# The projection moved into the one block that holds the attention and the experts, with the clearing of semaphores ahead of it

## The edit

`project` returns its five engine programs as a stage, which run first in the third block; the block of its own, with the barrier behind it, is gone. The clearing of semaphores and its barrier now stand between `prepare` and that block. TensorE waits for all sums of values before it writes the second pair of scores of the first sequence (banks 5 and 6). The projection's tiles share memory with tiles of the causal attention, so that one's clearing on VectorE (`clear_vector`) now stands behind the first attention. Several steps of one engine that each had a counter of their own now share one, and TensorE's top-1 scores wait for the last of those steps (`hot_s`) where they waited for the second (`tie_s`).

```diff
-        def project():
+        def project(own):
...
-            with ExitStack() as own, nc.Block() as block:
...
-                @block.sync
-                def _(sp):
+            def on_sync(sp):
...
+            stage = Stage(on_sync, on_tensor, on_scalar, on_vector, on_gpsimd)
+            stage.v_sum = v_sum
+            return stage
...
                     pe.wait_ge(max_s, earlier(n * PAIRS + u - (n < AHEAD)))
+                    if not causal and n == 0 and u == 1:
+                        pe.wait_ge(leader.v_sum, 2 * NG)
                     s_pair = score_banks(n, u)
...
             def score(pe, g):
                 pe.wait_ge(kept, g.n + 1)
-                pe.wait_ge(tie_s, earlier(g.n))
+                pe.wait_ge(hot_s, earlier(g.n))
...
-                dve.tensor_reduce(top[p][:], view, AX_X, ALU.max).then_inc(top_s, 1)
-                dve.wait_ge(top_s, g.n + 1)
+                dve.tensor_reduce(top[p][:], view, AX_X, ALU.max).then_inc(chain_s, 1)
+                dve.wait_ge(chain_s, 4 * g.n + 1)
...
         prepare()
-        project()
         clear_semaphores()
         with ExitStack() as own:
             tiles = attention_tiles(own)
+            with ExitStack() as its:
+                projected = project(its)
             after = Stage(None, None, None, None, None)
-            cross = attention(0, own, tiles, follower=after)
+            cross = attention(0, own, tiles, leader=projected, follower=after)
...
                 def _(sp):
+                    projected.sync(sp)
                     cross.sync(sp)
...
                 def _(dve):
+                    projected.vector(dve)
+                    cross.vector(dve)
                     causal.clear_vector(dve)
-                    cross.vector(dve)
                     top1.vector(dve)
```

More of the change, by code:

```diff
@@ L352, in row_rstd @@
             pool.wait_ge(ln.mv_s, g.n + 1)
-            pool.tensor_tensor(ln.veps[g.p][:], ln.mv[g.p][:, :, 1], epsilon[:], ALU.add).then_inc(ln.veps_s, 1)
+            pool.tensor_tensor(ln.veps[g.p][:], ln.mv[g.p][:, :, 1], epsilon[:], ALU.add).then_inc(ln.power_s, 1)
             pool.wait_ge(ln.xn_s, earlier(g.n - 1))
             pool.tensor_tensor(ln.minus[g.p][:], ln.mv[g.p][:, :, 0], minus_one[:], ALU.mult)
-            pool.wait_ge(ln.veps_s, g.n + 1)
-            pool.tensor_tensor(ln.rstd[g.p][:], ln.veps[g.p][:], minus_half[:], ALU.pow).then_inc(ln.rstd_s, 1)
-            pool.wait_ge(ln.rstd_s, g.n + 1)
+            pool.wait_ge(ln.power_s, 2 * g.n + 1)
+            pool.tensor_tensor(ln.rstd[g.p][:], ln.veps[g.p][:], minus_half[:], ALU.pow).then_inc(ln.power_s, 1)
+            pool.wait_ge(ln.power_s, 2 * g.n + 2)
             pool.tensor_tensor(ln.shift[g.p][:], ln.minus[g.p][:], ln.rstd[g.p][:], ALU.mult).then_inc(ln.shift_s, 1)
@@ L373, in __init__ @@
                 self.xn = two("xn", [128, G, D])
-                self.stats_s, self.mv_s, self.veps_s, self.rstd_s, self.shift_s, self.xn_s = (
-                    sem(f"{name}_{k}") for k in ("stats", "mv", "veps", "rstd", "shift", "xn"))
+                self.stats_s, self.mv_s, self.power_s, self.shift_s, self.xn_s = (
+                    sem(f"{name}_{k}") for k in ("stats", "mv", "power", "shift", "xn"))
         def rows(x, g):
             return x[bass.ds(g.n * G, G)].rearrange("b t d -> t b d")
-        def project():
+        def project(own):
             KEYS = 2
@@ L388, in project @@
             kq_out = [[sem(f"pj_kq_out{p}{i}") for i in range(3)] for p in range(2)]
-            with ExitStack() as own, nc.Block() as block:
[L390 to L404, removed]
-                @block.sync
-                def _(sp):
[L408 to L441, removed]
-                        for t in range(G):
[L443 to L515, removed]
-                    def stats(g):
-                        dve.wait_ge(x_in[g.p], g.turn * 16 + 16)
-                        row_stats(dve, g, x_of(g), ln)
-                    def rests(g):
-                        for i, (_, b, _) in enumerate(items):
-                            dve.wait_ge(part0, g.n * 3 + i + 1)
-                            dve.wait_ge(part2, earlier((g.n - 1) * 3 + i + 1))
-                            dve.scalar_tensor_tensor(out=rest[i][:], in0=kq_bank[i][:], scalar=b[:],
-                                                     in1=part(g, i, 0), op0=ALU.add, op1=ALU.subtract
-                                                     ).then_inc(rest0, 1)
-                    def keep_values(g):
-                        for l in range(2):
-                            dve.wait_ge(v_ps, g.n * 2 + l + 1)
-                            dve.tensor_tensor(
-                                values[l][:, g.n * G:(g.n + 1) * G, :, 0:DH],
-                                v_bank[l][:].rearrange("t (b h d) -> t b h d", b=G, d=DH),
-                                bv[l][:].unsqueeze(1).broadcast_to([128, G, D]).rearrange("t b (h d) -> t b h d", d=DH),
-                                ALU.add).then_inc(v_sum, 1)
-                    for g in (FIRST, FIRST.after()):
-                        stats(g)
-                    for n in range(NG):
-                        g = Group(n // 2, n % 2)
-                        if n + 2 < NG:
-                            stats(g.after().after())
-                        rests(g)
-                        keep_values(g)
-                @block.gpsimd
-                def _(pool):
-                    def cut(g, i):
-                        pool.wait_ge(part1, g.n * 3 + i + 1)
-                        pool.wait_ge(kq_out[g.p][i], earlier(g.turn * STORED))
-                        pool.tensor_tensor(part(g, i, 2), rest[i][:], part(g, i, 1), ALU.subtract
-                                           ).then_inc(part2, 1)
-                    def bias(g):
-                        pool.wait_ge(ln.xn_s, g.n + 1)
-                        pool.tensor_tensor(x_of(g), x_of(g), bo[0][:].unsqueeze(1).broadcast_to([128, G, D]), ALU.add)
-                    row_rstd(pool, FIRST, ln)
-                    row_rstd(pool, FIRST.after(), ln)
-                    for n in range(NG):
-                        g = Group(n // 2, n % 2)
-                        if n + 2 < NG:
-                            row_rstd(pool, g.after().after(), ln)
-                        for i in range(3):
-                            cut(g, i)
-                        bias(g)
@@ new lines, in project @@
+            two = lambda k, shape, dt=F32: [sb(f"pj_{k}{p}", shape, dt, own) for p in range(2)]
+            ln = Norm("pj_ln", own)
+            c_g, c_t, x_t = two("c", [128, G, D]), two("ct", [128, GT]), two("xt", [128, GT])
+            parts = [[sb(f"pj_parts{p}{i}", [128, 3, GT], BF16, own) for i in range(3)] for p in range(2)]
+            rest = [sb(f"pj_rest{i}", [128, GT], to=own) for i in range(3)]
+            ct_bank, xt_bank, kq_bank, v_bank = bank[0], bank[1], bank[2:5], bank[5:7]
@@ new lines, in project, with x_of, part, load @@
+            items = [(wk[0], bk[0], k_parts[0]), (wk[1], bk[1], k_parts[1]), (wq[0], bq[0], q_parts)]
+            def x_of(g):
+                return x_res[:, g.n * G:(g.n + 1) * G, :]
+            def part(g, i, k):
+                return parts[g.p][i][:, 2 - k if i < KEYS else k, :]
+            def on_sync(sp):
+                def load(g):
+                    sp.wait_ge(c_turned, earlier(g.n - 1))
+                    sp.dma_start(c_g[g.p][:], rows(a["ctx_1024"], g)).then_inc(c_in[g.p], 16)
+                    sp.wait_ge(ln.stats_s, earlier(g.n - 1))
+                    sp.dma_start(x_of(g), rows(a["x"], g)).then_inc(x_in[g.p], 16)
+                def store(g):
+                    for i, (_, _, to) in enumerate(items):
+                        sp.wait_ge(part2, g.n * 3 + i + 1)
+                        store_parts(sp, to[g.n], parts[g.p][i], kq_out[g.p][i])
+                def early(g):
+                    for i, side in ((0, "k"), (2, "q")):
+                        sp.wait_ge(kq_out[g % 2][i], STORED * (g // 2 + 1))
+                        load_side(sp, 0, g, side, early_in[0])
+                load(FIRST)
+                load(FIRST.after())
+                load(FIRST.after().after())
+                for n in range(NG):
+                    if n + 3 < NG:
+                        load(Group((n + 3) // 2, (n + 3) % 2))
+                    store(Group(n // 2, n % 2))
+                    if n >= 2 and n - 2 < QK_BUFS:
+                        early(n - 2)
+                for s in kq_out[0] + kq_out[1]:
+                    sp.wait_ge(s, STORED * (NG // 2))
@@ new lines, in on_tensor, with turn, products, body @@
+            def on_tensor(pe):
+                def turn(g):
+                    pe.wait_ge(c_in[g.p], g.turn * 16 + 16)
+                    pe.wait_ge(c_kept, earlier(g.n))
+                    for t in range(G):
+                        mm = pe.transpose(ct_bank[:, t * T:(t + 1) * T], c_g[g.p][:, t, :], ident[:])
```

(151 more changed lines are left out.)

## What the kernel has to compute

```python
x = x + attention0(layernorm(x), ctx, ctx)        # 16 heads of 8, no mask
x = x + top1_ffn(layernorm(x))                    # argmax gate, 8 experts of 128x128, + x inside
x = x + attention1(layernorm(x), ctx, ctx)        # 16 heads of 8, causal
x = x + top2_ffn(layernorm(x))                    # softmax router, 8 experts of 128-352-128, silu
# x and ctx are (32, 128, 128) f32; each attention adds q @ Wq + bq, k @ Wk + bk, v @ Wv + bv, o @ Wo + bo
```

## Where the time went without the edit

| what | value |
|---|---|
| median of 3 runs | 789.82 us |
| profiled execution, its own time | 790.41 us |
| span of the profile | 788.5 us |
| PE, DVE, ACT, POOL busy | 79%, 61%, 50%, 45% of the span |
| granted TensorE clock, mean (1 is full) | 0.92 |
| eight score matmuls (L679), at 117.64 us and at 132.29 us | 0.61 us, 0.40 us |
| chain that ended last | PE 47%, DVE 18%, issue 7%, ACT 5%, POOL 5% |

### Profiler output for the unedited kernel

The page is one execution under the profiler, slowest core; times in us unless marked ns, Lnnn a source line. Parts: engine busy times, 40 slices in busy tenths (PEclk is TensorE's granted clock), DMA queues, the critical chain, the costliest instruction groups (busy, mean ns, idle before and its releaser), DMA issues.

```text
span 788.5 us, 22858 instructions
## 1 busy us (share of the span) xinstructions
PE 620.5 (79%) x8205; PEld 474.2 (60%) x8205; DVE 482.7 (61%) x1255; ACT 392.4 (50%) x901; POOL 357.5 (45%) x553
## 2 busy tenths in 40 slices
PE   1583558999989789999789888888740999999970
PEld 1352335777766544545466666666530999999970
DVE  1362247777774467676667988889544455555535
ACT  0584334777666433444367566666630444444430
POOL 5384341101111125444245577877874355555550
PEclk9997676999999999999799999999955899999995
DMA  3379960433483104568621533400011222222219
GB/s 76 105 257 182 186 202 3 93 102 103 109 242 68 41 38 192 185 236 290 254 67 18 103 105 106 103 27 26 25 45 55 55 66 66 63 63 67 63 35 319
DMA packets 65085, 87.58 MB, mean 111 GB/s; under 512 B 11208, under 2 KB 52432, under 8 KB 64976
## 3 DMA queue, kind: packets, MB, share of 16 engines
q1 hardware_dynamic: 56400, 75.04, 33.6%
q0 software_dynamic: 4352, 8.99, 3.7%
q10 hardware_dynamic: 4224, 2.10, 0.9%
HBM read 43.99 MB, written 41.96 MB: 109 GB/s over the span
## 4 chain that ended last, share of the span: by engine, by line
PE 47%; DVE 18%; issue 7%; ACT 5%; POOL 5%; DMA 2%; SPq 1%; ACTq 0%; POOLq 0%; DVEq 0%
PE bank L1595 12%; DVE nm L945 8%; PE bank L1603 6%; PE bank L1454 4%; PE bank L720 3%; PE bank L679 3%; PE bank L731 3%; POOL sorted_in L1150 2%; PE bank L702 2%; ACT pr L826 2%; PE bank L705 2%; PE bank L742 2%; PE bank L738 1%; POOL pr L1120 1%; DMA kk<-results 1%
## 5 line engine op out<-in xcount | busy, mean ns | idle before, releaser
L826 ACT ACTIVATE pr<-bank 128x512 f32<-128x512 f32 x256 | 146.9, 603 | 80.7 <-PE bank L705 76.8
L945 DVE TENSOR_REDUCE nm<-bank 128x8 f32<-128x1024 f32 x128 | 155.7, 1222 | 35.9 <-PE bank L679 34.6
L1595 PE MATMUL bank<-exxt,qq 128*128 128x128 f32 (+1 forms) x864 | 109.7, 278 | 0.7 <-ACT exxt L1633 0.7
L1595 PEld LDWEIGHTS bank<-exxt,qq 128*128 128x128 f32 (+1 forms) x864 | 101.8, 186 | 1.1 <-ACT exxt L1633 1.1
L1120 POOL TENSOR_SCALAR_AFFINE_SELECT pr<-pr 128x1024 f32<-128x1024 f32 x64 | 69.7, 1089 | 58.2 <-ACT pr L826 57.5
L1569 POOL DMA_INDIRECT results<-exy,exre x72 | 71.2, 988 | 31.6 <-issue 31.6
L720 PE MATMUL bank<-pr,values 128*9 128x128 f32 x2048 | 82.0, 279 | 2.5 <-POOL pr L1120 2.4
L702 PE MATMUL bank<-qq,kk 48*128 48x128 bf16 x1024 | 75.8, 222 | 3.6 <-ACT pr L826 2.6
L705 PE MATMUL bank<-mt,pick 64*128 64x128 bf16 x1024 | 75.9, 222 | 0.0
L1454 PE MATMUL bank<-e0ch,expert_w 128*128 128x512 f32 x128 | 69.1, 622 | 7.5 <-DVE e0ch L1423 7.5
L1670 DVE TENSOR_TENSOR exhi<-bank,exsi 128x384 f32<-128x384 f32 x72 | 40.2, 558 | 56.9 <-PE bank L1595 46.7
(11 more groups left out here) (209 smaller groups left out, 1159.4 us busy)
## 6 DMA issues: line engine op xcount, KB each, us to landing
sorted_in<-values SPq DMA_DIRECT2D x25, 715.0 KB, 6.1
k_parts<-pj_parts SPq DMA_DIRECT2D x16, 384.0 KB, 4.9
kk<-k_parts SPq DMA_DIRECT2D x64, 96.0 KB
qq<-q_parts SPq DMA_DIRECT2D x64, 96.0 KB
exx<-sorted_in SPq DMA_DIRECT2D x72, 65.0 KB
kk<-k_parts SPq DMA_DIRECT2D x64, 64.0 KB
qq<-q_parts SPq DMA_DIRECT2D x64, 64.0 KB
q_parts<-pj_parts SPq DMA_DIRECT2D x8, 384.0 KB, 5.5
```

The source lines that it names most:

```text
L826: act.activation(probs[c], st_bank[(n * NC + c) % ST][:], ACT.Exp, scale=scale).then_inc(exp_s, 1)
L945: dve.tensor_reduce(neg_max[n % 2][:, u * 2 * C4:(u + 1) * 2 * C4], score_banks(n, u).rearrange("q (h k) -> q h k", k=T), AX_X, ALU.max, n ...
L1595: mm = pe.matmul(to[q.p][0:fn, f * T:(f + 1) * T], own_w[q.p][:, w0 + f0:w0 + f0 + fn], x, start=True, stop=True)
```

## On the chip

Change in run time: -0.45%.

The changed kernel takes 785.03 us (median of 17 runs, 779.83 to 786.82), the kernel before 788.44 us in its 17 runs (782.36 to 792.18). The ratio is 0.9955, with a 95% interval of 0.9935 to 0.9975: 3.5 us less, between 2.0 and 5.1 us. In a later series the same program measured 785.36 us against 788.12 us, ratio 0.9948 (0.9923 to 0.9973). The profiled execution took 785.03 us, with a span of 783.2 us.

A forecast was written before the change was run, and what follows sets the result against it. The prediction took the boundary between projection and attention, not an engine, as the bound: 6.4 us saved there less 1.0 us for the clearing at the start, 5.4 us, gave 784.3 us, range 781.3 to 787.0 us.

The forecast's parts named there:

- The reductions can start where VectorE comes free, 6.4 us saved: Start of attention: VectorE, free at 109.93 us, begins the maxima reductions then instead of at 116.36 us; 6.4 us saved.
- the first scores need only banks the projection has left: Start of attention: the first pair of scores needs banks 0 and 1 alone, left by the projection by 107.18 us.
- The second pair hides behind the first reduction: Start of attention: the second scores wait for the last sum of values, but have the first reduction, 1.18 us, as cover.
- GpSimd splits the first maxima about 1 us late, inside its slack: Start of attention: GpSimd ends its bias near 113.1 us and splits about 1 us late against VectorE, within today's slack.
- Some 1.0 us is paid at the start for the clearing: Ahead of the projection: a boundary with a clear takes 1.2 us, one without 0.3 us, so some 1.0 us is added.
- A shorter half clock is worth under 1 us: TensorE, 115.7 to 130 us: less idling may shorten the half clock, worth under 1 us; iterations nearly as long either way.
- the sum: 6.4 - 1.0 = 5.4 us: Whole kernel: 6.4 us saved at the attention's start less 1.0 us paid for the moved clearing, giving 784.3 us.
- faster by over 0.5%: Whole kernel: the outcome called faster, given chance 0.78, against 0.17 for within 0.5% and 0.05 for slower.
- The strongest slower case of the forecast: Last experts, TensorE the chain: ten more microseconds of half clock would cost about 5 us, ending at 790 us; slower 0.05.

## Review

### Why the gain is real and smaller than forecast

**The main cause.** The projection ended in a wait of all engines for its last store; in one block only SyncE waits for it, whose next loads come 20 us later. VectorE's way from the last sum of values to the first reduction of maxima was 6.43 us and is -0.08 us, 6.5 us less, and it is the same to 0.1 us in every trace of its kind. With only the wait for the landed stores put back, that way was 5.22 us and the kernel took 790.67 us; with the projection in a block of its own again, it was 5.77 us and the kernel took 791.06 us. The change takes 785.03 us. Against the kernel before, in the same series each, these are ratios of 1.0033, 1.0033 and 0.9955, so the wait is the cause, by 6.1 us of measured time between the kernels with and without it (3.7 to 8.7 us, an estimate from the intervals). In the series in which the wait was put back, the changed kernel with its clearing done twice, which has no such wait, took 783.90 us, 6.8 us less. Of the 6.5 us, 5.3 us are the wait up to the landing, 0.55 us the handover between blocks, 0.65 us the clearing.

**"The reductions can start where VectorE comes free, 6.4 us saved"** was right: 6.53 us between the two traces, 6.51 us by the gaps. That the first scores need only banks the projection has left was right too: they are written at 107.20 us. The second pair hides behind the first reduction, as forecast; six reductions run in 6.87 us without a pause.

**"GpSimd splits the first maxima about 1 us late, inside its slack"** held. It splits 3.64 us behind the first reduction (113.47 us against 109.83 us), 2.49 us before, and from the first reduction to ScalarE's first copy of an output it is 13.95 us in both traces.

**"Some 1.0 us is paid at the start for the clearing"** was sized from the wrong boundary. One clearing costs the first load 0.45 us there: 0.47 us from the start of the last copy without one, 0.92 us with one, 1.37 us with two. With 0.45 us in its place the sum would have been 6.0 us, further from what was measured. The 1.2 us read at the other boundary held the handover, 0.55 us, and a clearing that is 0.65 us there.

**"A shorter half clock is worth under 1 us"** held, at nothing. The granted clock between 110 and 130 us, the value behind the POOL column, in the kernel before and in the changed one:

```profile
110.00:130.00 20.00, 10.15 (x155) 6.96 (x155) 11.35 (x13) 3.51 (x9) 5.14 (x13) 0.50 0.17 60
```

```profile
110.00:130.00 20.00, 16.18 (x287) 11.23 (x289) 15.28 (x16) 8.49 (x19) 5.88 (x17) 0.66 0.17 61
```

The mean rises because full speed comes back earlier. Half speed (1.2 GHz) still holds for the first iterations, only 6.5 us earlier: eight score matmuls take 0.61 us up to the ones at 127.59 us before, up to those at 121.05 us now, and 0.40 us from 132.29 us and from 125.60 us. The way from the first reduction to the first output is as long as it was.

**The step that failed is the sum: 6.4 - 1.0 = 5.4 us, from one trace, taken as what the measured time would show.** It made "faster by over 0.5%" the likely case, and the measured gain is 3.5 us, 0.45% (0.25% to 0.65%), in the second series 0.52% (0.27% to 0.77%). (789.82 less 5.4 is 784.4 us, not the 784.3 us that was written.) Two things are wrong in it. The base was 789.82 us, three runs; over 17 runs the kernel before has 788.44 us. And the point where the attention starts is not fixed. In three traces with the clearing only behind the projection its last sum of values ends at 108.6 to 109.9 us, mean 109.2 us; in eight with a clearing ahead at 108.8 to 112.4 us, mean 110.3 us; one program had 109.9 us and 112.4 us. That stretch is paced by transfers, DMA 92 to 95% busy from 60 to 96 us, and a start later by 0.45 us is neither hidden there for sure nor passed on unchanged. Taken together the traces give 6.5 us of gap less 1.1 us of a later end, 5.4 us, with a spread of 1 to 2 us on the second term. That 785.03 us lies so near 784.3 us is luck in part: the base was 1.4 us too high and the gain 1.9 us too large, and the two nearly cancel.

**What stays open.** The measured 3.5 and 4.1 us are below that, though their intervals reach 5.1 and 6.1 us. Behind the first reduction the way as a whole shows no loss: 664.2 to 668.2 us in four traces with the early start (mean 666.3 us), 663.7 to 669.6 us in the seven others (mean 666.9 us). Inside it, one step does differ. From the first top-1 group to the second it is 15.1 to 15.3 us in the three traces with the clearing only behind the projection, and 16.35 to 17.53 us in six of the eight with a clearing ahead; the two of the change have 16.37 and 17.53 us. TensorE's first two products of the step take 1.45 and 2.08 us in these two, 1.12 us in the kernel before, and the granted clock from 260 to 268 us is 0.79 and 0.59, where the kernel before has 1.00. Whether the change brings this on was not tested, as the other two with a clearing ahead have 15.25 us. Tried as the taker of the rest, with no cost seen: the shared counters with the later top-1 score wait (ratio 0.9996, room for 1.3 us), the clearing moved (1.0009, room for 3.1 us) or added (1.0002, room for 2.2 us), and the burst of weights, without which the change still gains 2.7 us over its counterpart, no more. The two kernels that put the wait back are 2.6 us slower than the kernel before, where their gaps are even shorter; they share with the change the new places of the projection's tiles. Two kernels, both with the old wait and a clearing ahead, differ in those places alone: the one with the new places has a ratio 0.0024 higher, 1.9 us, which the spread of the runs does not settle.

**The strongest slower case of the forecast**, a half clock for longer over the last experts, did not come: in the changed kernel's trace the granted clock is 1.00 from 610 to 690 us and 0.98 from there to 765 us, where the kernel before has 0.97 and 1.00.

### What to carry to other kernels

A boundary between blocks cost here what its slowest outstanding work cost, and that is often a store that nobody behind it needs yet: read how long each engine stands still there, name the few real dependencies (here one bank pair), and wait for those alone. Price the boundary part by part, since the clearing and the handover were 1.2 us of 6.5 us. And before a gain of half a per cent is forecast from one trace, look whether the stage ahead is paced by transfers: its end moved by 2.5 us between two executions of the same program, more than five times the 0.45 us that one clearing costs at the start.

### What the runs showed of the hardware

A store of 384 KB from SBUF to HBM releases a waiting TensorE 2.58 us after its issue, though it keeps SyncE's queue busy for only 0.36 us. The Trainium skill, "DMA: Bandwidth & Descriptors", section "Anatomy of one DMA — SWDGE (gpsimd) path", gives each DMA of GpSimd's path a fixed cost of about 2.0 us, most of it the wait for the confirmed write; this store went by SyncE's path, and its 2.58 us, which hold the moving of the 384 KB too, are of the same order.

TensorE can stand still for about 2 us with nothing to wait for that the profile shows. The chain of waits of the changed kernel calls 1.98 us at 226.68 us "issue", in the middle of the burst of weights; half a clock follows, so that sixteen matmuls of 0.62 us take 1.04 us, and two iterations take 11.5 us instead of 8.3 us. The transfers of that stretch, 219 to 229 us:

```profile
DMA  9999999999999999999999999999999999985967
...
q1 hardware_dynamic: 3930, 3.06, 109.3%
q8 instruction: 1, 0.02, 0.7%
```

A single transfer of instructions, 0.02 MB, falls into a stretch where the DMA engines are full. The Trainium skill, "Runtime: NRT & Kernel Launch", section "Instruction fetch mechanics", says that each engine's sequencer fetches its instructions in blocks of 16 KiB by a DMA queue of its own while it executes; a transfer of that size, as the row rounds it, is what stands there. In all five traces with a pause over 1.2 us a transfer of instructions starts 0.4 to 1.1 us ahead of it; but such transfers stand in the traces without a pause too, four of them between 215 and 240 us in the kernel with the shared counters alone. That the pause is such a fetch held up by the weights is argued, not shown. Shown is that a pause of 1.69 to 1.98 us stood between 226 and 236 us in four of the nine traces with the burst, the kernel before among them, and not in the second trace of the change; that with the weights spread it moved in one kernel to 165.66 us, 1.8 us behind the issue of a 1.4 MB load, and that in the other none over 1.2 us was left; and that spreading took 2.4 us (0.8 to 4.2 us) off the kernel before.
